# Side work of a fused transformer kernel laid out anew, with the carried counts and the second norm moved to GpSimd and ScalarE

### What does this kernel compute?

```python
xn = _layernorm(x, axis=-1)
x = x + _L0_attn_ref(xn, ...) + _L0_ffn_ref(xn, ...)

# _L0_attn_ref: 16 heads of 8; the state is scanned over the tokens
S = b[..., None, None] * S + pkt[..., :, None] * vt[..., None, :]
z = b[..., None] * z + pkt
...
# _L0_ffn_ref: 16 query heads, 4 key heads of 64
h = x + _attention(_rmsnorm(x, g1), wq, wk, wv, wo)
return h + _moe(_rmsnorm(h, g2), router_w, router_b, w1, w2, w3)

# _moe: two of 8 experts for each token, with a capacity
vals, idx = jax.lax.top_k(logits, TOPK)
scores = jax.nn.softmax(vals, axis=-1)
oh = jax.nn.one_hot(idx, E, dtype=jnp.float32)
pos = jnp.cumsum(jnp.cumsum(oh, axis=0), axis=1).astype(jnp.int32)
emask = oh * (pos < cap)
tmask = jnp.sum(emask, axis=-1)
assign = jnp.einsum('tke,e->tk', emask, jnp.arange(E, dtype=jnp.float32)).astype(jnp.int32)
m = jnp.max(assign, axis=-1)
```

### What was edited?

All side steps get new places in the table; a part is shown. G3 (the one-hot counts carried over the four tiles of an image) and the carried sums of P3 go from VectorE to GpSimd; the one-hot of the pick goes from P3 to P2. P2 multiplies both choices in one instruction and takes the maximum without the sum before it. The second norm H1R is divided: ScalarE scales by the root, then the new step HG on GpSimd multiplies by g2. New semaphores join the engines, and three steps wait for more or for something else: LG for the last G3, XH for the last Q, and the first WO for H1S in place of H1R.

```diff
...
-    put(0, 4, ("LV", 0, 0), ("QL", 0, 2), ("BX", 0, 0), ("LN", 1, 0))
...
-    put(1, 1, ("LW", 0, 0))
...
-    put(1, 3, ("LP", 0, 2), ("Q", 0, 4))
...
-    put(3, 0, ("LP", 0, 3), ("QH", 0, 4))
...
-    put(3, 2, ("QL", 0, 4))
-    put(3, 3, ("EE", 0, 1), ("H1R", -1, 0))
-    put(3, 4, ("KH", 0, 1), ("Q", 0, 5))
...
-    put(4, 0, ("XF", -1, 0), ("LE", 0, 1))
...
-    put(5, 0, ("G2", -1, 0))
...
-    put(6, 4, ("G3", -1, 0))
...
-    put(9, 1, ("P2", -1, 0))
...
-    put(10, 3, ("QR", 1, 0), ("K", 1, 0))
...
-    put(11, 7, ("LO", 0, 5), ("QL", 1, 0), ("KH", 1, 0))
...
-    put(12, 1, ("KL", 1, 0))
-    put(12, 3, ("Q", 1, 1))
...
-    put(12, 7, ("P3", -1, 0))
...
...
+    put(1, 1, ("LN", 1, 0), ("RR", 0, 0))
...
+    put(1, 3, ("EE", 0, 0), ("K", 0, 1), ("WO", -1, 7))
+    put(1, 5, ("LP", 0, 2), ("QL", 0, 4))
+    put(2, 0, ("LW", 0, 0))
...
+    put(2, 7, ("H1R", -1, 0), ("KH", 0, 1), ("Q", 0, 5))
...
+    put(3, 3, ("HG", -1, 0))
...
+    put(5, 5, ("XF", -1, 0), ("LS", 0, 0), ("QR", 0, 6))
...
+    put(7, 3, ("G2", -1, 0))
...
+    put(8, 4, ("G3", -1, 0), ("QH", 0, 7), ("Q", 1, 0))
...
+    put(9, 5, ("QR", 1, 0), ("K", 1, 0))
...
+    put(11, 2, ("RR", 0, 5), ("QL", 1, 0), ("ZB", 0, 0))
...
+    put(11, 7, ("LO", 0, 4), ("KH", 1, 0), ("Q", 1, 1))
+    put(12, 1, ("LO", 0, 5), ("LS", 0, 7), ("KL", 1, 0))
...
+    put(12, 7, ("P2", -1, 0))
...
+    put(13, 5, ("P3", -1, 0), ("Q", 1, 2), ("WO", 0, 5))
...
-    "xf": ("H1R",), "res": ("XR",), "elu": ("EE",), "eluexp": ("EE",), "lphi": ("LE",), "zbe": ("BX",),
+    "xf": ("HG",), "scaled": ("H1R",), "res": ("XR",), "elu": ("EE",), "eluexp": ("EE",), "lphi": ("LE",), "zbe": ("BX",),
-    "oh": ("G3",), "share": ("RK",), "top": ("LG",), "dif": ("DX",), "dexp": ("DX",), "pick": ("P3",), "rk": ("R2",),
+    "oh": ("G3",), "share": ("RK",), "top": ("LG", "G2"), "chosen": ("P2",), "dif": ("DX",), "dexp": ("DX",), "pick": ("P3",), "rk": ("R2",),
...
+            routed = [0]
+
+            def link(ins):
+
+                routed[0] += 1
+                ins.then_inc(s_route, 1)
+                pool.wait_ge(s_route, routed[0])
...
+                    if kind == "G3":
+
+                        pool.wait_ge(s_top, at("top", "G2", rel, 0))
+                        if b + rel > 0:
+                            pool.wait_ge(s_share, b + rel)
+                        nc.gpsimd.tensor_tensor(tk[:, 0, :, 0], mx[:, 1, :], mx[:, 0, :], ALU.subtract).then_inc(s_dif, 1)
+                        nc.gpsimd.tensor_copy(ohc[:, 0], carry[:, :, :])
+                        link(nc.gpsimd.tensor_tensor(ohc[:, 1], carry[:, :, :], oh[:, 0], ALU.add))
+                        for n in range(2, NT):
+                            link(nc.gpsimd.tensor_tensor(ohc[:, n], ohc[:, n - 1], oh[:, n - 1], ALU.add))
+                        nc.gpsimd.tensor_tensor(carry[:, :, :], ohc[:, NT - 1], oh[:, NT - 1], ALU.add).then_inc(s_oh, 1)
+                        pool.wait_ge(s_oh, at("oh", "G3", rel, 0))
+                    if kind == "P3":
+
+                        pool.wait_ge(s_chosen, at("chosen", "P2", rel, 0))
+                        nc.gpsimd.tensor_copy(pickc[:, 0], pcarry[:, :])
+                        link(nc.gpsimd.tensor_tensor(pickc[:, 1], pcarry[:, :], pick[:, 0], ALU.add))
+                        for n in range(2, NT):
+                            link(nc.gpsimd.tensor_tensor(pickc[:, n], pickc[:, n - 1], pick[:, n - 1], ALU.add))
+                        nc.gpsimd.tensor_tensor(pcarry[:, :], pickc[:, NT - 1], pick[:, NT - 1], ALU.add).then_inc(s_pick, 1)
+                        pool.wait_ge(s_pick, at("pick", "P3", rel, 0))
+                    if kind == "HG":
+
+                        pool.wait_ge(s_scaled, at("scaled", "H1R", rel, 0))
+                        nc.gpsimd.tensor_tensor(xf, xf, row("g2").unsqueeze(1).to_broadcast([P, NT, D]), ALU.mult).then_inc(s_xf, 1)
...
+            pool.wait_ge(s_setup, 1)
             run_bodies(pool, body)
...
                         if i == 0:
-                            when(pe, s_xf, at("xf", "H1R", rel - 1, 0))
+                            when(pe, s_var, at("var", "H1S", rel - 1, 0))
...
                         act.wait_ge(s_ea, at("ea", "XG", rel, 0))
+                        if b + rel > 0:
+                            act.wait_ge(s_fill, at("fill", "Q", rel - 1, HQ // 2 - 1))
...
+                    elif kind == "H1R":
+
+                        if b + rel > 0:
+                            act.wait_ge(s_scat, 16 * NT * (b + rel))
+                        act.wait_ge(s_rstd, at("rstd", "H1S", rel, 0))
+                        for n in range(NT):
+                            last = nc.scalar.activation(xf[:, n, :], h1[:, n, :], ACT.Copy, scale=st[:, 7, n:n + 1])
+                        last.then_inc(s_scaled, 1)
...
-                    elif kind == "H1R":
-                        if b + rel > 0:
-                            dve.wait_ge(s_scat, 16 * NT * (b + rel))
-                        dve.wait_ge(s_rstd, at("rstd", "H1S", rel, i))
-                        for n in range(NT):
-                            last = v.scalar_tensor_tensor(xf[:, n, :], h1[:, n, :], st[:, 7, n:n + 1], row("g2"),
-                                                          ALU.mult, ALU.mult)
-                        last.then_inc(s_xf, 1)
-                        own = (s_xf, at("xf", *step))
...
                         filled(step)
+                        if b + rel > 0:
+                            dve.wait_ge(s_dif, b + rel)
...
-                            link(v.tensor_tensor(oh[:, :, k, :], less, bcast(mi[:, :], E), ALU.is_equal))
+                            last = v.tensor_tensor(oh[:, :, k, :], less, bcast(mi[:, :], E), ALU.is_equal)
+                            if k == 1:
+                                last.then_inc(s_top, 1)
+                                own = (s_top, at("top", *step))
                             if k == 0:
+                                link(last)
                                 v.scalar_tensor_tensor(lg[:, 1], oh[:, :, 0, :], -3.0e38, lg[:, 0], ALU.mult,
                                                        ALU.add).then_inc(s_top, 1)
                                 own = (s_top, at("top", *step))
-                    if kind == "G2":
-                        own = (s_chain, chained[0])
-                    elif kind == "G3":
-                        v.tensor_copy(ohc[:, 0], carry[:, :, :])
-                        link(v.tensor_tensor(ohc[:, 1], carry[:, :, :], oh[:, 0], ALU.add))
-                        for n in range(2, NT):
-                            link(v.tensor_tensor(ohc[:, n], ohc[:, n - 1], oh[:, n - 1], ALU.add))
-                        v.tensor_tensor(carry[:, :, :], ohc[:, NT - 1], oh[:, NT - 1], ALU.add).then_inc(s_oh, 1)
-                        v.tensor_tensor(tk[:, 0, :, 0], mx[:, 1, :], mx[:, 0, :], ALU.subtract).then_inc(s_dif, 1)
-                        own = (s_dif, at("dif", "DX", rel, 0))
...
-                        for k in range(2):
-                            last = v.tensor_tensor(emi[:, :, k, :], em[:, :, k, :], iota, ALU.mult)
-                        link(last)
-                        link(v.tensor_reduce(tk[:, 2], emi[:, :, :, :], AX.X, ALU.add))
-                        link(v.tensor_tensor(tk[:, 3, :, 0], tk[:, 2, :, 0], tk[:, 2, :, 1], ALU.max))
-                        own = (s_chain, chained[0])
-                    elif kind == "P3":
-                        iota = const("iota").unsqueeze(1).to_broadcast([P, NT, E])
-                        v.tensor_copy(pickc[:, 0], pcarry[:, :])
-                        link(v.tensor_tensor(pick[:, :, :], iota, tk[:, 3, :, 0:1].to_broadcast([P, NT, E]), ALU.is_equal))
-                        link(v.tensor_tensor(pickc[:, 1], pcarry[:, :], pick[:, 0], ALU.add))
-                        for n in range(2, NT):
-                            link(v.tensor_tensor(pickc[:, n], pickc[:, n - 1], pick[:, n - 1], ALU.add))
-                        v.tensor_tensor(pcarry[:, :], pickc[:, NT - 1], pick[:, NT - 1], ALU.add).then_inc(s_pick, 1)
-                        own = (s_pick, at("pick", *step))
+                        link(v.tensor_tensor(emi[:, :, :, :].rearrange("p n k e -> p (n k) e"),
+                                             em[:, :, :, :].rearrange("p n k e -> p (n k) e"),
+                                             const("iota").unsqueeze(1).to_broadcast([P, NT * 2, E]), ALU.mult))
+                        link(v.tensor_reduce(tk[:, 3, :, 0], emi[:, :, :, :].rearrange("p n k e -> p n (k e)"), AX.X, ALU.max))
+                        v.tensor_tensor(pick[:, :, :], iota, tk[:, 3, :, 0:1].to_broadcast([P, NT, E]), ALU.is_equal)\
+                            .then_inc(s_chosen, 1)
+                        own = (s_chosen, at("chosen", *step))
```

More of the change, by code:

```diff
@@ L70, in put @@
         side[n] += [(at, st) for st in steps]
-    put(0, 0, ("WO", -1, 6), ("BL", 0, 0), ("QR", 0, 3))
-    put(0, 2, ("LP", 0, 0))
```

(127 more changed lines are left out.)

### What did one profiled run look like?

How to read it: one execution, slowest core, us unless ns; L and a number is a source line. 1 busy time by engine, 2 the same in 40 slices (tenths; PEclk the granted TensorE clock), 3 DMA queues, 4 the chain that set the end, 5 groups by cost and what they waited for, 6 DMA issues and landing times.

```text
span 1095.6 us, 19747 instructions
## 1 busy us (share of the span) xinstructions
PE 893.5 (82%) x6130; PEld 666.3 (61%) x6130; DVE 837.8 (76%) x1978; ACT 620.9 (57%) x1759; POOL 583.8 (53%) x566
## 2 busy tenths in 40 slices
PE   2459879799889988899889998999899698942993
PEld 1347647666666666676667676667666576631662
DVE  3248857999789878998899789978898679743562
ACT  1237646576566656675668556756666556601550
POOL 1337664476536744575467547645675447421255
PEclk9579899999989999999989999999899899965997
DMA  4486655624373246424733473347334642222420
GB/s 151 114 233 194 184 173 136 153 49 98 102 162 75 71 108 161 96 69 102 179 77 88 96 182 79 84 100 166 92 76 99 154 101 59 86 69 73 109 83 28
DMA packets 67127, 123.58 MB, mean 113 GB/s; under 512 B 14210, under 2 KB 24708, under 8 KB 65744
## 3 DMA queue, kind: packets, MB, share of 16 engines
q1 hardware_dynamic: 59936, 87.32, 32.1%
q10 hardware_dynamic: 1152, 16.78, 7.0%
q0 software_dynamic: 5936, 18.22, 4.8%
HBM read 30.65 MB, written 20.83 MB: 47 GB/s over the span
## 4 chain that ended last, share of the span: by engine, by line
PE 35%; DVE 18%; SPq 13%; DMA 12%; issue 10%; POOL 8%; ACT 3%; POOLq 0%; DVEq 0%; ACTq 0%
DMA r_swap<-r_sin 6%; SPq L569 5%; PE bank L792 5%; PE bank L779 5%; PE bank L764 3%; PE bank L932 3%; DVE negm L1164 3%; PE bank L765 3%; PE bank L802 2%; POOL rot L651 2%; SPq L588 2%; PE bank L723 2%; DMA klo<-row_l 2%; DVE row_out L1327 2%; SPq L589 2%
## 5 line engine op out<-in xcount | busy, mean ns | idle before, releaser
L1007 ACT ACTIVATE p_area<-bank,negm 128x128 f32<-128x128 f32 (+3 forms) x512 | 270.5, 529 | 176.4 <-DVE negm L1164 174.1
L764 PE MATMUL bank<-kh,qs 128*128 128x128 f32 (+3 forms) x512 | 206.5, 403 | 98.7 <-ACT p_area L1007 41.4
L1164 DVE TENSOR_REDUCE negm<-bank 128x1 f32<-128x128 f32 (+3 forms) x512 | 237.3, 477 | 53.8 <-PE bank L766 51.8
L1019 ACT ACTIVATE pt<-bank 128x384 f32<-128x384 f32 (+1 forms) x384 | 201.9, 526 | 95.2 <-PE bank L779 93.8
L779 PE MATMUL bank<-c_all,p_area 128*128 128x128 f32 x1280 | 211.9, 282 | 2.0 <-ACT pt L1019 2.0
L764 PEld LDWEIGHTS bank<-kh,qs 128*128 128x128 f32 x512 | 101.1, 197 | 135.3 <-ACT p_area L1007 72.5
L651 POOL TENSOR_TENSOR rot<-rot,r_swap 128x512 f32<-128x512 f32 x80 | 106.4, 1330 | 140.9 <-DMA r_swap<-r_sin 139.3
L765 PE MATMUL bank<-klo,qs 128*128 128x128 f32 (+3 forms) x512 | 169.7, 331 | 0.0
L669 POOL COPY rden_q<-rden 128x256 f32<-128x256 f32 x128 | 59.0, 461 | 194.9 <-DVE rden L1169 193.1
L792 PE MATMUL bank<-pt,v 128*64 128x512 f32 (+3 forms) x1024 | 152.0, 439 | 1.3 <-ACT v L989 1.3
L779 PEld LDWEIGHTS bank<-c_all,p_area 128*128 128x128 f32 x1280 | 145.5, 146 | 9.8 <-ACT pt L1019 3.3
(11 more groups left out here) (212 smaller groups left out, 1633.4 us busy)
## 6 DMA issues: line engine op xcount, KB each, us to landing
r_swap<-r_sin SPq DMA_DIRECT2D x320, 64.0 KB, 2.0
qs<-row_h SPq DMA_DIRECT2D x128, 128.0 KB, 2.3
qs<-row_l SPq DMA_DIRECT2D x128, 128.0 KB, 2.4
lin_area<-v_rows ACTq DMA_DIRECT2D x8, 2048.0 KB, 13.5
sorted_rows<-empty_row POOLq DMA_DIRECT2D x15, 774.0 KB, 5.7
kh<-row_h SPq DMA_DIRECT2D x64, 128.0 KB, 2.4
klo<-row_l SPq DMA_DIRECT2D x64, 128.0 KB, 2.4
p_area<-sorted_rows SPq DMA_DIRECT2D x29, 129.0 KB, 2.1
```

What stands on the lines that cost most here:

```text
L764: nc.tensor.matmul(bk[:, 0:w], tile(qs[:, n % NQ, :], qt), kh[:, n // G, 0:w], start=True, stop=False)
L1007: nc.scalar.activation(prob[:, n % NH, QOFF[qt]:QOFF[qt] + w], score_bank[scored(b, rel, n, qt)][:, 0:w], ACT.Exp, bias=negm[:, n % NH, qt ...
L1019: nc.scalar.activation(pt[:, n % NH, POFF[js[0]]:POFF[js[0]] + w], turn_bank[(n * 3 + piece) % 2][:, 0:w], ACT.Copy).then_inc(s_p, 1)
L1164: v.tensor_reduce(negm[:, n % NH, qt:qt + 1], score_bank[scored(b, rel, n, qt)][:, 0:(qt + 1) * P], AX.X, ALU.max, negate=True).then_inc(s ...
```

### What were the times without the change?

| | before |
|---|---|
| time, median of 3 runs | 1099.11 us (1095.81 to 1101.91) |
| profiled execution: time, and span of the profile | 1097.44 us, 1095.6 us |
| busy share of the span: PE, VectorE (DVE), ScalarE (ACT), GpSimd (POOL) | 82%, 76%, 57%, 53% |
| chain of waits by engine | PE 35%, DVE 18%, SP's queue 13%, DMA 12%, issue 10%, POOL 8%, ACT 3% |

### What did the forecast say?

PE and VectorE together were taken to bound the kernel, each busy 101 of 112.3 us a body. Saving 4 us in seven bodies, 28 us, and adding 5 at the end gave 1099 - 28 + 5 = 1076 us, range 1052 to 1099.

### Did it help?

Run time went down by 6.1%.

The changed kernel takes 1034.32 us (median of 4 runs, 1031.08 to 1037.6) beside 1100.51 us for the kernel before: a ratio of 0.939, 95% interval 0.9335 to 0.9446, or about 66 us less. The profiled execution took 1037.3 us, its span is 1035.1 us.

A forecast was written before the change was run, and what follows sets the result against it.

The forecast's parts named there:

- PE's busy time stays at 101 us a body: In full bodies TensorE stays the limit, so VectorE's relief mostly idles; a third counts, about 3 us a body.
- x and the DMAs: In each body, the shorter wait for x and fewer DMA collisions were to save 1 us.
- VectorE is relieved of 9 to 10 us a body: Per body: norm 3.1 us, carried counts 3.6, copy, smaller sums and halved P2 some 3 more.
- Moving LN removes the wait for x: LN goes from head 0, slot 4, to head 1, slot 1; the wait, about 1.7 us each, should go.
- LW at head 2 ends most of the collision of the broadcast with the swap: Behind the QLs and K swap, LW should mostly avoid the collision; Q4's swap stood 9.4 us in the chain.
- The end grows by 5 us: In the last image's router, two more crossings and GpSimd's small instructions cost some 5 us.
- The way to the other side: GpSimd's eleven small instructions hold its queue 11.2 us a body; half reaching the end costs 39 us: about 1115 us, slower 0.12.

### Why the kernel is faster, and why by more than was predicted

**The cause.** A head is here the stretch between the first exponents of two neighbouring heads, 16 to a body. In this kernel most heads last as long as the fuller of TensorE and VectorE is busy in them. The new table levels the two over the heads and shortens waits in which neither works, and under it work taken from VectorE pays more. With the new table alone the kernel took 1066.06 us, 35 us less than before. The new engines (the norm on ScalarE and GpSimd, the counts and the sums of P3 on GpSimd, the shorter P2) gave another 32 us under the new table, and 10 us under the old one. Of the 32, moving the carried counts from VectorE to GpSimd is worth 18 us: with the counts alone put back on VectorE the changed kernel took 1052.63 us, and the one head that holds them 8.8 in place of 5.7 us. The second norm is worth nothing that shows: with it alone back on VectorE the kernel took 1035.13 us. The 13 us left of the 66 fall to the shorter P2 and to P3, by difference; these weren't run alone, but the two heads that hold them took 15.6 us a body with the new table alone and 13.8 in the changed kernel. TensorE's granted clock does not explain the gain: its mean is 0.933 before and 0.936 after.

An account of the six bodies behind the first agrees. Adding up, head by head of each body, the busy time of the fuller of the two engines gives 107.5 us a body before, 105.9 with the new table alone, 103.5 with the counts put back, and 101.2 in the changed kernel. The bodies took 112.9, 110.2, 108.1 and 105.8 us, which is 4 to 6 us above that sum each time. With the new engines under the old table the sum is 103.1 us, but the body took 110.9, 7.8 us above it where before it was 5.4; 1.5 us of that lie in the head after the counts, where GpSimd's queue was late, and 3.4 us in head 4 (2.2 before). Leaving the additions out altogether under the old table removed that wait in the head after the counts (sum 105.3, body 111.3 us). With LN and LW alone moved the sum is 107.9 and the body 117.0 us; 6.0 us of the difference lie in head 4.

What the new table alone brings is by the traces partly levelling and partly shorter waits. Its trace is 31 us shorter: 16 us in the six bodies, 5 in the first and 10 in the last. In the six bodies 1.6 of 2.7 us a body are the smaller sum and 1.1 shorter waits. In the first body all of it is waiting, in the last a good half, and much of both is one wait, told below under LW. In all some 14 us are levelling and 18 shorter waits, while the start is 2 us longer and the end 1 shorter. This division was read from the traces and not tested by runs. Which of the moved steps bring the 35 us stays open, as they were not moved one by one, nor were the two waits run apart that the new places need.

**The prediction, point by point.** It said 1076 us, 1052 to 1099 us; the kernel takes 1034.32.

- *PE's busy time stays at 101 us a body, so most of VectorE's gain becomes idle time, and a third of it, 3 us a body, counts.* This step failed. It took the body as one whole and gave the table no term of its own beside x and the DMAs; the new table alone is worth 35 us. TensorE's 101 us were not spread like VectorE's: heads full on VectorE stood beside heads full on TensorE. Idle time did not grow: VectorE's fell from 13.5 to 10.8 us a body and TensorE's from 11.5 to 6.4. The body fell by 7.1 us and not by 4, and the first and last bodies by 6.5 and 12.5 us.
- *VectorE is relieved of 9 to 10 us a body.* It was mis-sized: its busy time fell by 4.4 us (99.4 to 95.0, means of six bodies) in the changed kernel, and by 8.0 with the new engines under the old table. Under the new table other instructions became longer, the LayerNorm's from 0.34 to 0.69 us and the router's mask from 0.66 to 1.21 us.
- *Moving LN removes the wait for x.* The wait went, from 8.9 to 0.3 us between 300 and 900 us. Heads 2 and 3 together took 15.0 us before and 14.2 in the changed kernel. Under the old table it brought nothing: with LN and LW alone moved the wait went too, but the two heads took 15.3 us.
- *LW at head 2 ends most of the collision of the broadcast with the swap.* In the six bodies this was wrong. ScalarE stood still for 4.69 us before and 5.24 us after in one body's head 4, waiting for a rotation that waits for a swap's DMA; only that it is the swap of the second K now, in place of that of the fifth Q, of which the fourth DMA is issued 0.4 us behind the broadcast and lands after 10.9 us, where the three ahead of it took 2.0. With LN and LW alone moved the kernel became slower, 1120.8 us, and the wait 8.35 us. The gain of the six bodies comes in spite of it. At the two ends it was right in part. In the last body before, two of the four DMAs of a QL were issued 0.4 and 1.0 us behind the broadcast and took 12.4 to 12.7 us, and TensorE waited for these rows and ran no instruction for 8.5 us (columns: us, busy us and instructions of PE, PEld (its weight loads), DVE, ACT and POOL, granted clock, DMA share, GB/s):

```profile
868.70:877.20 8.50, 0.00 (x0) 0.00 (x0) 1.85 (x4) 0.56 (x2) 0.00 (x0) 0.60 0.97 208
```

With the new table alone the QL of that place is issued ahead of the broadcast, its four DMAs land after 2.2 to 2.4 us, and heads 3 and 4 of that body took 18.5 in place of 23.8 us; in the first body they took 24.2 in place of 27.7.
- *The end grows by 5 us.* It did not: 145.6 us before and 144.2 us after, from the last head's first exponent on. No row stood behind the 5 us.
- *The way to the other side: GpSimd's small instructions cost 1.02 us, as its power does, and hold up its queue.* The power does take 1.02 us, but the counts' additions 0.42 us in the mean and 0.22 in the median. Under the old table the queue was late, and the head after the counts took 7.7 in place of 5.7 us, which is all that the head of the counts had won there, but no more than a part of the gain.

### What carries over to other kernels?

Where engines hand work to each other in fixed rounds, add up the busy time of the fuller engine round by round; the sum over a whole body hides that two engines are full at different times. Moving work off an engine pays up to the next engine's busy time in that very round, and nothing in a round that waits for something else: here the counts kept VectorE busy for 4.5 us in one place and were worth 2.1 us there, and for 3.2 us in another and were worth 3.1, and the norm's 1.3 us were worth nothing. Count what is given back in the next round as well. Lay out the rounds first, then move work, and price a large transfer by what its new place collides with.

### What did the runs show of the hardware?

VectorE's instructions with both inputs in SBUF stretch when GpSimd works beside them; those with one input in a PSUM bank do not. By one line in the kernel before (instruction, count, least, median and greatest ns, first and last start, shapes), the norm and then a rotation's product out of PSUM:

```profile
L1327 DVE SCALAR_TENSOR_TENSOR row_out<-h,st,rows_sb x32: 317/477/1459, 204.5 to 975.1; 128x128 f32<-128x128 f32 x32
```

```profile
L1339 DVE TENSOR_TENSOR rot<-bank,c_all x80: 649/690/692, 22.3 to 917.2; 128x512 f32<-128x512 f32 x80
```

Sorting the first line's instructions by whether an instruction of GpSimd ran over less than a tenth or more than half of them, the medians are 341 ns (10 of them) and 1033 ns (21); of the second line they are 691 and 690 ns. The LayerNorm's instruction (`tensor_scalar`), with one large input in SBUF, goes by the same sorting from 335 (14 of them) to 630 ns (17) in the changed kernel. So the time of a small VectorE instruction depends on its place. The Trainium skill, SBUF — State Buffer, section "Who interferes with whom", states that a VectorE instruction with two SBUF inputs contends with a GpSimd instruction that reads SBUF, that one with at most one, outside the two-port modes, does not, and that `tensor_scalar` can enter such a mode; the trace agrees, with the numbers just given.

A DMA issued just behind a large one lands late: behind the 2048 KB broadcast a swap's DMA of 64 KB took 10.9 us where the one 0.6 us ahead of it took 2.0, though the two come from different engines' queues.

TensorE's clock fell behind an idle stretch. In the run with LN and LW moved alone, two neighbouring stretches:

```profile
557.70:562.90 5.20, 0.00 (x0) 0.00 (x0) 0.00 (x0) 1.28 (x4) 1.87 (x2) 0.94 0.79 173
562.90:570.00 7.10, 5.66 (x23) 4.63 (x24) 4.48 (x13) 5.65 (x16) 3.90 (x4) 0.50 0.28 65
```

TensorE did nothing for 5.2 us, and in the 7.1 us behind them its granted clock was 0.50, the lower level of 1.2 GHz. The matmuls that transpose the exponents took 429 ns in the mean there (6 between 563 and 570 us) and 275 at the full clock (40 between 577 and 600 us). So work behind a stall for a DMA can be slower too; what that adds to the kernel's time was not taken apart.
